# Table lines read as upper halves of words, both choices on VectorE, and the order of the first splits, in a conditioned FFN kernel

## The chip, the cores and the metric

The kernel runs on one core of one Trainium2 chip. The metric is the device time of one execution in microseconds (us).

## The reference

For each of 128 batches a 32x32 matrix is chosen from a table of 16 by an index, and applied to the channels of x (32 channels, 512 features). The result h goes through a linear layer W with bias, and through eight low-rank experts A, B of rank 16 whose sum m is added with a clamped factor; x itself is added at the end.

```python
def _L0_cond_ref(x, condition, weights):
    W = weights[condition]                       # (128, 32, 32) from a table (16, 32, 32)
    return jnp.einsum('bct,bcd->bdt', x, W)

def _L0_ffn_ref(x, W, b, A, B, p_scores):        # x here is the result above
    z = jnp.einsum('bsd,od->bso', x, W) + b
    u = jnp.einsum('bsd,edr->ebsr', x, A)
    m = jnp.einsum('ebsr,ero,e->bso', u, B, p_scores)
    norm_z = jnp.linalg.norm(z, axis=-1, keepdims=True)
    norm_m = jnp.linalg.norm(m, axis=-1, keepdims=True)
    gamma = jnp.minimum(C_CLAMP * norm_z / (norm_m + EPS), 1.0)
    return z + gamma * m

x = x + _L0_ffn_ref(_L0_cond_ref(x, itok_B_0_15, L0_cond_weights), ...)
```

## The kernel before

**Tiling.** The 4096 rows of x (batch and channel) are 32 tiles of 128 rows, four batches each, and a step handles two tiles, j = 0 and 1; there are 16 steps. For each tile TensorE computes h transposed (`mix_channels`, L550: four f32 matmuls of 128 columns, eight records in the trace, with the tile of x as weights and the block-diagonal `mix[j]` moving), then z = h W (`product_z`, twelve matmuls of 512 columns), u = A h for both tiles (`product_u`, twelve of 256 columns) and m = u B (`product_m`, three of 512). W, A, B, h and u each stand as a high part in the fast f32 format and a low part that holds the rest: the product is hi x hi + hi x lo + lo x hi. ScalarE makes the high parts (`w_hi`, `ht_hi`, `a_hi`, `b_hi`), VectorE subtracts them from the source for the low parts (`w_lo`, `ht_lo`, `a_lo`, `b_lo`).

**Order.** Each engine has its program written out by hand, with semaphores between them; an engine takes its own instructions in that order. `pairs` (L200) runs steps 0 and 1 unrolled, the middle ones in a loop, the last two unrolled. In step 0 TensorE runs `mix_channels` for both tiles, `first_product_z` (L594: all hi x hi for four slices k of W, then all with `w_lo`, then all with `ht_lo`), `product_u`, and then the h of step 1's first tile, z of tile 1, m of tile 0, and so on.

**The matrices of the blocks.** From step 1 on, GpSimd fetches the matrix rows of each tile by an indirect DMA (`gather`, L272) with indices in `mix_index`, and spreads them into `mix[j]` (`spread_next`). Step 0 takes another way. The whole table is loaded as lines (`lines`, L221, 128 partitions x 4 x 32). It is split into three bf16 parts, so that bf16 matmuls can pick lines from it without loss: ScalarE casts the high part (L343), and VectorE in `split_lines` (L450) takes the rest (L452), casts the middle part (L455) and subtracts for the low part (L457). `choice[j]` is a 0/1 matrix of bf16, 128 x 4 x 128, that says which line of the table each row of tile j takes; it is a product of `line_is` and `cond_is`, made for tile 0 on VectorE (L438) and for tile 1 on GpSimd (L290). TensorE multiplies four slices of `choice[j]` with the three parts (L584, 96 columns each), for both tiles, and VectorE adds the three parts (`first_spread`, L462) and spreads them into `mix[j]` (L467). The index cast (`mix_index`, L443) stands between VectorE's choice and `split_lines`; GpSimd's first two gathers wait for it.

**Dummy matmuls.** TensorE runs matmuls on a zeroed tile `warm` that nobody reads: two of 512 columns at the start, four of 512 (L577) ahead of the wait for the table's parts, and two of 128 (L590) behind both tiles' choices.

**Queues.** ScalarE issues the four loads of W (L328, one slice k each), then waits for `lines`. SyncE issues the index, `lines`, x tiles 0 and 1 (L216) and the scores; it then waits for the last slice of W (L228) and issues A (L229), x tile 0 of step 1, B, the bias and x tile 1 of step 1. ScalarE's order after the loads is: high part of the lines, W slices 0 and 1, h tile 0, W slices 2 and 3, h tile 1, A, B. VectorE's order after the lines is: `first_spread` 0 and 1, W slices 0 to 3, h tiles 0 and 1, A, B scaled, B's low part, then the loop's `add_bias`.

Of the kernel before, what the change touches and what calls it, by code (L numbers as in the profile page):

```python
# [9 lines left out]
ALU = mybir.AluOpType  # L10
# [11 lines left out]
def adaln_ffn(nc, x, cond, cond_w, w_t, bias, a_t, b_lora, p_scores, out):  # L22
# [26 lines left out]
    with ExitStack() as ctx:  # L49
# [34 lines left out]
        line_rest = sb("line_rest", [P, per_row, chan])  # L84
        line_parts = sb("line_parts", [P, per_row, PARTS, chan], BF16)
# [67 lines left out]
        rest_done = sem("rest_done")  # L153
        middle_done = sem("middle_done")
        low_done = sem("low_done")
# [38 lines left out]

        def wait_freed(eng, freed, count):

            if not (isinstance(count, int) and count == 0):
                eng.wait_ge(freed, count)
# [15 lines left out]
        def _(sp):  # L214
# [14 lines left out]
            sp.dma_start(a_raw[:, :, :], a_t.rearrange("(k p) r -> p k r", p=P)).then_inc(a_in, 16)  # L229
# [26 lines left out]
        def _(pool):  # L256
# [21 lines left out]
            def spread_next(s, pair, par, j):  # L278
# [8 lines left out]
            pool.wait_ge(block_set, nbatch)  # L287
            pool.wait_ge(line_is_done, 1)
            pool.wait_ge(cond_is_done, 1)
            nc.gpsimd.tensor_tensor(choice[1][:, :, :, :], line_is[:, :, :].unsqueeze(2)  # L290
                                    .to_broadcast([P, per_row, nbatch, chan]),
                                    cond_is[:, 1, :].unsqueeze(1).unsqueeze(3)
                                    .to_broadcast([P, per_row, nbatch, chan]), ALU.mult).then_inc(choice_done[1], 1)
# [30 lines left out]
        def _(act):  # L324
# [15 lines left out]
            for k in range(K):  # L340
                load_w(k)
            act.wait_ge(lines_in, 16)
            nc.scalar.copy(line_parts[:, :, 0, :], lines[:, :, :]).then_inc(high_done, 1)  # L343
            for k in range(K // 2):
                split_w(k)
            split_ht(0, 0)
            for k in range(K // 2, K):
                split_w(k)
# [55 lines left out]
        def _(dve):  # L404
# [10 lines left out]
            for n in range(nbatch):  # L415
# [22 lines left out]
            nc.vector.tensor_tensor(choice[0][:, :, :, :], line_is[:, :, :].unsqueeze(2)  # L438
                                    .to_broadcast([P, per_row, nbatch, chan]),
                                    cond_is[:, 0, :].unsqueeze(1).unsqueeze(3)  # L440
                                    .to_broadcast([P, per_row, nbatch, chan]), ALU.mult).then_inc(choice_done[0], 1)
# [7 lines left out]

            def split_lines():  # L450
                dve.wait_ge(high_done, 1)
                nc.vector.tensor_tensor(line_rest[:, :, :], lines[:, :, :], line_parts[:, :, 0, :], ALU.subtract)\  # L452
                    .then_inc(rest_done, 1)
                dve.wait_ge(rest_done, 1)
                nc.vector.tensor_copy(line_parts[:, :, 1, :], line_rest[:, :, :]).then_inc(middle_done, 1)  # L455
                dve.wait_ge(middle_done, 1)
                nc.vector.tensor_tensor(line_parts[:, :, 2, :], line_rest[:, :, :], line_parts[:, :, 1, :],  # L457
                                        ALU.subtract).then_inc(low_done, 1)
# [12 lines left out]
            split_lines()  # L471
            for j in range(TILES):
                first_spread(j)
            for k in range(K):
                split_w(k)
            for j in range(TILES):
                split_ht(j, 0)
# [71 lines left out]
        def _(pe):  # L549
# [29 lines left out]
            pe.wait_ge(middle_done, 1)  # L579
            pe.wait_ge(low_done, 1)  # L580
            for j in range(TILES):
                pe.wait_ge(choice_done[j], 1)
                for i in range(per_row):
                    last = nc.tensor.matmul(m_ps[j][:, 0:PARTS * chan],  # L584
                                            choice[j][:, i, :, :].rearrange("p n c -> p (n c)"),
                                            line_parts[:, i, :, :].rearrange("p a d -> p (a d)"),
                                            start=(i == 0), stop=(i == per_row - 1))
                last.then_inc(chosen[j], 1)
            for at in range(2):
                nc.tensor.matmul(z_ps[0][:, 0:P], warm[:, at * P:(at + 1) * P], warm[:, 0:P], start=True, stop=True)  # L590
# [3 lines left out]
            def first_product_z():  # L594
                pe.wait_ge(ht_hi_done[0], 1)
                rows_0 = slice(0, P)
                for k in range(K):
                    pe.wait_ge(w_hi_done, k + 1)
                    nc.tensor.matmul(z_ps[0][:, :], ht_hi[:, k, rows_0], w_hi[:, k, :],
                                     start=(k == 0), stop=False)  # L600
                for k in range(K):
                    pe.wait_ge(w_lo_done, k + 1)
                    nc.tensor.matmul(z_ps[0][:, :], ht_hi[:, k, rows_0], w_lo[:, k, :],
                                     start=False, stop=False)
                pe.wait_ge(ht_lo_done[0], 1)
                for k in range(K):
                    last = nc.tensor.matmul(z_ps[0][:, :], ht_lo[:, k, rows_0], w_hi[:, k, :],  # L607
                                            start=False, stop=(k == K - 1))
                last.then_inc(z_done[0], 1)

            def step(s, pair, par, has_next, has_after_next):
# [18 lines left out]
                def product_u():  # L630
                    pe.wait_ge(ht_hi_done[1], s + 1)
                    pe.wait_ge(ht_lo_done[1], s + 1)
                    if isinstance(s, int) and s == 0:
                        pe.wait_ge(a_hi_done, 1)
                        for k in range(K):
                            nc.tensor.matmul(u_ps[:, :], a_hi[:, k, :], ht_hi[:, k, :], start=(k == 0), stop=False)
                            nc.tensor.matmul(u_ps[:, :], a_hi[:, k, :], ht_lo[:, k, :], start=False, stop=False)
# [5 lines left out]
                        return  # L643
                    pe.wait_ge(a_lo_done, 1)
# [66 lines left out]
```

## Time and profile before

| | us |
|---|---|
| median of 3 runs | 179.24 |
| lowest, highest | 179.18, 179.46 |
| profiled execution, its own time | 179.22 |
| its span in the trace | 177.4 |

| engine | busy us | share of the span |
|---|---|---|
| TensorE, matmul | 169.2 | 95% |
| TensorE, weight load | 144.0 | 81% |
| VectorE | 96.6 | 54% |
| GpSimd | 90.7 | 51% |
| ScalarE | 75.1 | 42% |

How to read the rows further on: PE is TensorE's matmuls and PEld its weight loads, DVE VectorE, ACT ScalarE, POOL GpSimd, SP SyncE; a q behind the name is the engine's queue side, where DMAs are issued. L12 is line 12 of the kernel. Times are microseconds from the start of the span. A name such as `z_ps<-w_hi,ht_hi` is output and inputs without buffer numbers. Matmuls are pipelined: the ends that the trace gives contain the drain, so that starts tell the pace.

### The profile page before, as it was taken

The numbers are of one execution on the slowest core, as the hardware profiler recorded it, in microseconds if no ns is written. First come the engines' busy times: TensorE is split into PE (matmuls) and PEld (weight loads), VectorE is DVE, ScalarE is ACT, GpSimd is POOL, SyncE is SP. The second block draws the span as 40 slices with busy tenths as digits, with TensorE's granted clock in tenths as the row PEclk, the third lists the DMA queues.
The fourth block names the chain that finished last, engine by engine and source line by source line (L and its number), as shares of the span: only waits on it lengthen the run. The fifth ranks groups of instructions, "written<-read, shape, count | busy, mean of one in ns | idle before, by whom it ended". The sixth has DMA issues, their size and how long they took to land.

```text
span 177.4 us, 3305 instructions
## 1 busy us (share of the span) xinstructions
PE 169.2 (95%) x950; PEld 144.0 (81%) x950; DVE 96.6 (54%) x238; ACT 75.1 (42%) x248; POOL 90.7 (51%) x133
## 2 busy tenths in 40 slices
PE   6799999999999999999999999999999999999980
PEld 1679898888889888888889888888988888898850
DVE  6675473845546274645627373553738454462734
ACT  4154633336363433536353343636333353634341
POOL 6543757275573817466481737557272755622112
PEclk9999999999999999999999999999999999999999
DMA  5580242343323233332315233133423333330203
GB/s 180 204 255 34 70 177 68 118 129 90 109 84 142 67 134 110 118 106 79 118 67 173 71 118 122 63 121 71 170 67 118 122 98 92 98 136 4 102 16 118
DMA packets 12000, 19.25 MB, mean 109 GB/s; under 512 B 1785, under 2 KB 3162, under 8 KB 11994
## 3 DMA queue, kind: packets, MB, share of 16 engines
q1 hardware_dynamic: 10314, 17.50, 30.0%
q10 hardware_dynamic: 720, 1.18, 1.9%
q0 software_dynamic: 960, 0.49, 1.2%
q8 instruction: 3, 0.05, 0.2%
q14 instruction: 3, 0.02, 0.0%
HBM read 10.78 MB, written 8.39 MB: 108 GB/s over the span
## 4 chain that ended last, share of the span: by engine, by line
PE 85%; issue 5%; DVE 3%; ACT 2%; DMA 1%; POOLq 1%; POOL 1%; DVEq 0%; SPq 0%
PE h_ps L555 16%; PE z_ps L621 15%; PE z_ps L625 15%; PE z_ps L623 15%; PE u_ps L648 4%; PE u_ps L647 4%; PE m_ps L661 4%; PE u_ps L646 4%; PE m_ps L659 4%; PE m_ps L660 4%; DMA lines<-in_cond_w 1%; DVE w_lo L447 1%; POOL resid L315 1%; POOLq L49 1%; PE z_ps L607 1%
## 5 line engine op out<-in xcount | busy, mean ns | idle before, releaser
L315 POOL TENSOR_TENSOR resid<-z_sb,x_sb 128x512 f32<-128x512 f32 x32 | 41.0, 1282 | 71.1 <-DVE z_sb L496 71.1
L360 ACT ACTIVATE z_squares<-z_sb 128x512 f32<-128x512 f32 x32 | 20.2, 630 | 87.5 <-DVE z_sb L496 87.5
L621 PE MATMUL z_ps<-w_hi,ht_hi 128*128 128x512 f32 x124 | 50.3, 406 | 0.0
L623 PE MATMUL z_ps<-w_lo,ht_hi 128*128 128x512 f32 x124 | 49.0, 395 | 0.0
L625 PE MATMUL z_ps<-w_hi,ht_lo 128*128 128x512 f32 x124 | 48.9, 395 | 0.0
L555 PE MATMUL h_ps<-mix,x_sb 128*128 128x128 f32 x256 | 34.9, 282 | 0.3 <-DVE mix L467 0.3
L555 PEld LDWEIGHTS h_ps<-mix,x_sb 128*128 128x128 f32 x256 | 33.5, 198 | 1.9 <-issue 0.5
L496 DVE TENSOR_TENSOR z_sb<-z_ps,bias_all 128x512 f32<-128x512 f32 x32 | 22.0, 686 | 21.2 <-PE z_ps L625 21.1
L273 POOL DMA_INDIRECT mix_row<-in_cond_w,index_now x28 | 27.5, 981 | 6.4 <-issue 5.3
L625 PEld LDWEIGHTS z_ps<-w_hi,ht_lo 128*128 128x128 f32 x124 | 23.3, 188 | 5.7
L623 PEld LDWEIGHTS z_ps<-w_lo,ht_hi 128*128 128x128 f32 x124 | 23.3, 188 | 4.9
L621 PEld LDWEIGHTS z_ps<-w_hi,ht_hi 128*128 128x128 f32 x124 | 23.3, 188 | 4.9
L518 DVE SCALAR_TENSOR_TENSOR out_sb<-m_ps,gam,resid 128x512 f32<-128x512 f32 x31 | 23.3, 751 | 2.2
L408 DVE TENSOR_TENSOR ht_lo<-h_ps,ht_hi 128x512 fp32r<-128x512 f32 x32 | 21.9, 685 | 2.5 <-ACT ht_hi L337 2.5
L337 ACT CAST ht_hi<-h_ps 128x512 fp32r<-128x512 f32 x32 | 18.4, 574 | 4.0 <-PE h_ps L555 4.0
L365 ACT ACTIVATE m_squares<-m_ps 128x512 f32<-128x512 f32 x32 | 18.9, 590 | 1.9 <-PE m_ps L661 1.9
L502 DVE TENSOR_SCALAR gam<-m_norm 128x1 f32<-128x1 f32 x32 | 4.8, 149 | 26.4 <-ACT m_norm L375 26.4
L648 PE MATMUL u_ps<-ht_hi,a_lo 128*128 128x256 f32 x60 | 16.8, 279 | 0.0
L646 PE MATMUL u_ps<-ht_hi,a_hi 128*128 128x256 f32 x60 | 16.7, 279 | 0.0
L647 PE MATMUL u_ps<-ht_lo,a_hi 128*128 128x256 f32 x60 | 16.7, 279 | 0.0
L524 DVE TENSOR_TENSOR ut_lo<-u_ps,ut_hi 128x256 fp32r<-128x256 f32 x16 | 6.8, 425 | 16.8 <-ACT ut_hi L380 16.8
L283 POOL TENSOR_TENSOR mix<-own_block,mix_row 128x128 f32<-128x128 f32 x30 | 13.9, 466 | 3.9 <-PE h_ps L555 2.7
(81 smaller groups left out, 177.5 us busy)
## 6 DMA issues: line engine op xcount, KB each, us to landing
x_sb<-in_x SPq DMA_DIRECT2D x32, 256.0 KB, 2.7
out<-out_sb SPq DMA_DIRECT2D x31, 256.0 KB, 2.0
w_raw<-in_w_t ACTq DMA_DIRECT2D x4, 256.0 KB, 4.0
mix_row<-in_cond_w,index_now POOLq DMA_INDIRECT x28, 2.7
a_raw<-in_a_t SPq DMA_DIRECT2D x1, 256.0 KB, 3.0
b_raw<-in_b_lora SPq DMA_DIRECT2D x1, 256.0 KB, 4.7
bias_all<-in_bias SPq DMA_DIRECT2D x1, 256.0 KB, 4.9
out<-out_sb SPq DMA_DIRECT2D x1, 128.0 KB, 1.8
```

Source lines behind the costliest of these rows:

```text
L273: nc.gpsimd.indirect_dma_start(out=mix_row[par][j][:, :], out_offset=None, in_=mix_rows, in_offset=bass.IndirectOffsetOnAxis(ap=index, axi ...
L315: nc.gpsimd.tensor_tensor(resid[j][:, :], z_sb[j][:, :], x_sb[par][j][:, :], ALU.add)\
L408: nc.vector.tensor_tensor(ht_lo[:, :, at], h_ps[j][:, :, :], ht_hi[:, :, at].bitcast(F32), ALU.subtract).then_inc(ht_lo_done[j], 1)
L496: nc.vector.tensor_tensor(z_sb[j][:, :], z_ps[j][:, :], bias_all[:, :], ALU.add)\
L518: nc.vector.scalar_tensor_tensor(out=out_sb[j][:, :], in0=m_ps[j][:, :], scalar=gam[j][:, 2:3], in1=resid[j][:, :], op0=ALU.mult, op1=ALU. ...
L555: last = nc.tensor.matmul(h_ps[j][:, k, :], x_sb[par][j][:, k * P:(k + 1) * P], mix[j][:, :, :], start=True, stop=True)
L621: nc.tensor.matmul(z_ps[j][:, :], ht_hi[:, k, rows_j], w_hi[:, k, :], start=(k == 0), stop=False)
L623: nc.tensor.matmul(z_ps[j][:, :], ht_hi[:, k, rows_j], w_lo[:, k, :], start=False, stop=False)
L625: last = nc.tensor.matmul(z_ps[j][:, :], ht_lo[:, k, rows_j], w_hi[:, k, :], start=False, stop=(k == K - 1))
L646: nc.tensor.matmul(u_ps[:, :], a_hi[:, k, :], ht_hi[:, k, :], start=(k == 0), stop=False)
L647: nc.tensor.matmul(u_ps[:, :], a_hi[:, k, :], ht_lo[:, k, :], start=False, stop=False)
L648: last = nc.tensor.matmul(u_ps[:, :], a_lo[:, k, :], ht_hi[:, k, :], start=False, stop=(k == K - 1))
```

## The change

- The table's parts are no longer bf16 tiles. Part 0 is a full copy of the lines (still ScalarE, L343), part 1 is the lines minus their own upper halves, part 2 is part 1 minus its upper half; all are kept as 32-bit words, and TensorE reads the upper 16 bits of each word as bf16 (`upper`), with a step of two elements. VectorE's chain is two subtractions in place of a subtraction, a cast and a subtraction, and the first of them waits for the load itself, not for ScalarE.
- Both choices are made on VectorE: choice 0, the two subtractions, choice 1, and then the index cast. GpSimd makes none.
- TensorE runs one dummy of 256 columns behind each tile's choice matmuls, in place of two of 128 behind both.
- ScalarE splits slices 0 to 2 of W ahead of h tile 0, and slice 3 behind it.
- VectorE splits W slices 0 and 1, h tile 0, W slices 2 and 3, h tile 1.
- `first_product_z` takes hi x hi, then `ht_lo`, then `w_lo`; in step 0 `product_u` takes all `ht_hi` with `a_hi` first and waits for `ht_lo` of tile 1 behind them.
- A is loaded from ScalarE's queue behind the four slices of W, without a wait; SyncE's queue has one load less ahead of x, B, bias and x.

```diff
--- before.py
+++ after.py
@@ -81,8 +81,7 @@
         lines = sb("lines", [P, per_row, chan])
-        line_rest = sb("line_rest", [P, per_row, chan])
-        line_parts = sb("line_parts", [P, per_row, PARTS, chan], BF16)
+        line_parts = sb("line_parts", [P, per_row, PARTS, chan])
         line_off = sb("line_off", [P, per_row, chan], I32)
@@ -150,9 +149,7 @@
         high_done = sem("high_done")
-        rest_done = sem("rest_done")
-        middle_done = sem("middle_done")
-        low_done = sem("low_done")
+        rest_done = slots(sem, "rest_done", PARTS - 1)
         chosen = slots(sem, "chosen", TILES)
@@ -192,6 +189,10 @@
 
+        def upper(ap):
+
+            return ap.bitcast(BF16).rearrange("p a (d h) -> p a d h", h=2)[:, :, :, 1]
+
         def wait_freed(eng, freed, count):
@@ -226,7 +227,6 @@
             sp.wait_ge(w_in[K - 1], 16)
-            sp.dma_start(a_raw[:, :, :], a_t.rearrange("(k p) r -> p k r", p=P)).then_inc(a_in, 16)
             load_x(1, 1, 0)
@@ -284,13 +284,6 @@
 
-            pool.wait_ge(block_set, nbatch)
-            pool.wait_ge(line_is_done, 1)
-            pool.wait_ge(cond_is_done, 1)
-            nc.gpsimd.tensor_tensor(choice[1][:, :, :, :], line_is[:, :, :].unsqueeze(2)
-                                    .to_broadcast([P, per_row, nbatch, chan]),
-                                    cond_is[:, 1, :].unsqueeze(1).unsqueeze(3)
-                                    .to_broadcast([P, per_row, nbatch, chan]), ALU.mult).then_inc(choice_done[1], 1)
             pool.wait_ge(mix_index_done, 1)
@@ -339,13 +332,13 @@
                 load_w(k)
+            act.dma_start(a_raw[:, :, :], a_t.rearrange("(k p) r -> p k r", p=P)).then_inc(a_in, 16)
             act.wait_ge(lines_in, 16)
             nc.scalar.copy(line_parts[:, :, 0, :], lines[:, :, :]).then_inc(high_done, 1)
-            for k in range(K // 2):
+            for k in range(K - 1):
                 split_w(k)
             split_ht(0, 0)
-            for k in range(K // 2, K):
-                split_w(k)
+            split_w(K - 1)
             split_ht(1, 0)
@@ -435,10 +428,26 @@
             dve.wait_ge(cond_is_done, 1)
-            nc.vector.tensor_tensor(choice[0][:, :, :, :], line_is[:, :, :].unsqueeze(2)
-                                    .to_broadcast([P, per_row, nbatch, chan]),
-                                    cond_is[:, 0, :].unsqueeze(1).unsqueeze(3)
-                                    .to_broadcast([P, per_row, nbatch, chan]), ALU.mult).then_inc(choice_done[0], 1)
+
+            def choose(j):
+                nc.vector.tensor_tensor(choice[j][:, :, :, :], line_is[:, :, :].unsqueeze(2)
+                                        .to_broadcast([P, per_row, nbatch, chan]),
+                                        cond_is[:, j, :].unsqueeze(1).unsqueeze(3)
+                                        .to_broadcast([P, per_row, nbatch, chan]), ALU.mult).then_inc(choice_done[j], 1)
+
+            def split_lines(at):
+                if at == 0:
+                    dve.wait_ge(lines_in, 16)
+                else:
+                    dve.wait_ge(rest_done[at - 1], 1)
+                left = lines[:, :, :] if at == 0 else line_parts[:, :, at, :]
+                nc.vector.tensor_tensor(line_parts[:, :, at + 1, :], left, upper(left), ALU.subtract)\
+                    .then_inc(rest_done[at], 1)
+
+            choose(0)
+            for at in range(PARTS - 1):
+                split_lines(at)
+            choose(1)
             dve.wait_ge(index_summed, 1)
@@ -446,16 +455,6 @@
                                         ALU.subtract).then_inc(w_lo_done, 1)
-
-            def split_lines():
-                dve.wait_ge(high_done, 1)
-                nc.vector.tensor_tensor(line_rest[:, :, :], lines[:, :, :], line_parts[:, :, 0, :], ALU.subtract)\
-                    .then_inc(rest_done, 1)
-                dve.wait_ge(rest_done, 1)
-                nc.vector.tensor_copy(line_parts[:, :, 1, :], line_rest[:, :, :]).then_inc(middle_done, 1)
-                dve.wait_ge(middle_done, 1)
-                nc.vector.tensor_tensor(line_parts[:, :, 2, :], line_rest[:, :, :], line_parts[:, :, 1, :],
-                                        ALU.subtract).then_inc(low_done, 1)
 
@@ -468,13 +467,14 @@
 
-            split_lines()
             for j in range(TILES):
                 first_spread(j)
-            for k in range(K):
+            for k in range(K // 2):
                 split_w(k)
-            for j in range(TILES):
-                split_ht(j, 0)
+            split_ht(0, 0)
+            for k in range(K // 2, K):
+                split_w(k)
+            split_ht(1, 0)
             dve.wait_ge(a_hi_done, 1)
@@ -576,18 +576,18 @@
             pe.wait_ge(high_done, 1)
-            pe.wait_ge(middle_done, 1)
-            pe.wait_ge(low_done, 1)
+            for at in range(PARTS - 1):
+                pe.wait_ge(rest_done[at], 1)
             for j in range(TILES):
                                             choice[j][:, i, :, :].rearrange("p n c -> p (n c)"),
-                                            line_parts[:, i, :, :].rearrange("p a d -> p (a d)"),
+                                            upper(line_parts[:, i, :, :]),
                                             start=(i == 0), stop=(i == per_row - 1))
                 last.then_inc(chosen[j], 1)
-            for at in range(2):
-                nc.tensor.matmul(z_ps[0][:, 0:P], warm[:, at * P:(at + 1) * P], warm[:, 0:P], start=True, stop=True)
+                nc.tensor.matmul(z_ps[0][:, 0:2 * P], warm[:, j * P:(j + 1) * P], warm[:, 0:2 * P],
+                                 start=True, stop=True)
             for j in range(TILES):
@@ -598,13 +598,12 @@
                                      start=(k == 0), stop=False)
+                pe.wait_ge(ht_lo_done[0], 1)
+                for k in range(K):
+                    nc.tensor.matmul(z_ps[0][:, :], ht_lo[:, k, rows_0], w_hi[:, k, :], start=False, stop=False)
                 for k in range(K):
                     pe.wait_ge(w_lo_done, k + 1)
-                    nc.tensor.matmul(z_ps[0][:, :], ht_hi[:, k, rows_0], w_lo[:, k, :],
-                                     start=False, stop=False)
-                pe.wait_ge(ht_lo_done[0], 1)
-                for k in range(K):
-                    last = nc.tensor.matmul(z_ps[0][:, :], ht_lo[:, k, rows_0], w_hi[:, k, :],
+                    last = nc.tensor.matmul(z_ps[0][:, :], ht_hi[:, k, rows_0], w_lo[:, k, :],
                                             start=False, stop=(k == K - 1))
@@ -629,11 +628,12 @@
                     pe.wait_ge(ht_hi_done[1], s + 1)
-                    pe.wait_ge(ht_lo_done[1], s + 1)
                     if isinstance(s, int) and s == 0:
                             nc.tensor.matmul(u_ps[:, :], a_hi[:, k, :], ht_hi[:, k, :], start=(k == 0), stop=False)
+                        pe.wait_ge(ht_lo_done[1], 1)
+                        for k in range(K):
                             nc.tensor.matmul(u_ps[:, :], a_hi[:, k, :], ht_lo[:, k, :], start=False, stop=False)
@@ -641,6 +641,7 @@
                         return
+                    pe.wait_ge(ht_lo_done[1], s + 1)
                     pe.wait_ge(a_lo_done, 1)
```

## Rows read from the trace of the kernel before

**Rows 1.** The page: busy time of the engine, and the chain that ended last, by line.
```profile
PE 169.2 (95%) x950; PEld 144.0 (81%) x950; DVE 96.6 (54%) x238; ACT 75.1 (42%) x248; POOL 90.7 (51%) x133
...
PE h_ps L555 16%; PE z_ps L621 15%; PE z_ps L625 15%; PE z_ps L623 15%; PE u_ps L648 4%; PE u_ps L647 4%; PE m_ps L661 4%; PE u_ps L646 4%; PE m_ps L659 4%; PE m_ps L660 4%; DMA lines<-in_cond_w 1%; DVE w_lo L447 1%; POOL resid L315 1%; POOLq L49 1%; PE z_ps L607 1%
```

**Rows 2.** Busy time by stretch: stretch, its us, then each engine's busy us (count).
```profile
13.42:172.10 158.68, 158.68 (x901) 136.97 (x899) 84.66 (x202) 68.62 (x235) 82.44 (x113) 1.00 0.31 100
172.10:177.40 5.30, 0.00 (x0) 0.00 (x0) 2.79 (x8) 1.26 (x6) 1.27 (x1) 0.97 0.28 99
```

**Rows 3.** The chain that ended last, in order: start us, us, what.
```profile
1.17 2.55 DMA lines<-in_cond_w
...
6.95 2.06 PE h_ps L555 x8
...
14.99 0.89 PE h_ps L555 x8
...
16.59 0.23 PE z_ps L621
```

**Rows 4.** Timeline, 2.7 to 7.3 us: start, us, engine, line, operation, [idle before].
```profile
2.84 1.89 PE L577 MATMUL z_ps<-warm 128*128 128x512 bf16 x4
3.04 0.69 DVE L438 TENSOR_TENSOR choice<-line_is,cond_is 128x512 bf16<-128x512 bf16 x1
3.12 1.51 POOL L290 TENSOR_TENSOR choice<-line_is,cond_is 128x512 bf16<-128x512 bf16 x1 [0.77 <-DVE cond_is L433]
...
4.07 0.71 DVE L452 TENSOR_TENSOR line_rest<-lines,line_parts 128x128 f32<-128x128 f32 x1 [0.24 <-ACT line_parts L343]
...
5.64 0.80 PE L584 MATMUL m_ps<-line_parts,choice 128*128 128x96 bf16 x8 [0.91 <-DVE line_parts L457]
6.15 0.26 DVE L462 TENSOR_REDUCE mix_row<-m_ps 128x32 f32<-128x96 f32 x1 [0.77 <-PE m_ps L584]
...
6.51 0.29 DVE L467 TENSOR_TENSOR mix<-own_block,mix_row 128x128 f32<-128x128 f32 x1
...
6.95 0.76 PE L555 MATMUL h_ps<-mix,x_sb 128*128 128x128 f32 x2 [0.30 <-DVE mix L467]
```

**Rows 5.** Timeline of TensorE in two narrow windows around 9.7 and 10.1 us.
```profile
9.43 0.56 PE L555 MATMUL h_ps<-mix,x_sb 128*128 128x128 f32 x2
...
9.82 0.50 PE L555 MATMUL h_ps<-mix,x_sb 128*128 128x128 f32 x3
```

**Rows 6.** DMA: x issues, x tile 0, tile 1; W issues, W2, W3; gathers; A.
```profile
1.60 0.90 SPq L216 DMA_DIRECT2D x_sb<-in_x  x2
...
DMA to landing us min/median/max: 4.7/4.7/4.7
...
DMA to landing us min/median/max: 5.3/5.3/5.3
...
0.80 1.84 ACTq L328 DMA_DIRECT2D w_raw<-in_w_t  x4
...
DMA to landing us min/median/max: 4.9/4.9/4.9
...
DMA to landing us min/median/max: 5.4/5.4/5.4
...
mix_row<-in_cond_w,mix_index POOLq DMA_INDIRECT x2, 2.6
...
a_raw<-in_a_t SPq DMA_DIRECT2D x1, 256.0 KB, 3.0
```

**Rows 7.** Timeline, 9 to 15.9 us, of ScalarE, VectorE, TensorE, VectorE.
```profile
9.03 0.59 ACT L337 CAST ht_hi<-h_ps 128x512 fp32r<-128x512 f32 x1 [3.96 <-PE h_ps L555]
...
11.65 1.28 DVE L408 TENSOR_TENSOR ht_lo<-h_ps,ht_hi 128x512 fp32r<-128x512 f32 x2
...
12.39 1.20 PE L607 MATMUL z_ps<-w_hi,ht_lo 128*128 128x512 f32 x4
...
15.22 0.68 DVE L496 TENSOR_TENSOR z_sb<-z_ps,bias_all 128x512 f32<-128x512 f32 x1
```

## The prediction

> **What bounds the kernel now.** I read the page first: TensorE is busy 95% of the span and carries 85% of the chain that ended last; the only transfer on that chain is the table's load [rows 1]. Then the busy time by stretch: from 13.42 us, where the first product u begins, TensorE is busy 158.68 of 158.68 us until 172.10, and the last 5.30 us are the epilogue on the other engines [rows 2]. So the span is the start of that u, plus 158.7, plus 5.3: 177.4 us. Around the span lie 179.22 - 177.4 = 1.8 us; the profiled execution stands at the median of the runs, 179.24. Everything in the diff lies ahead of 13.42 us, and nothing in the loop changes. The question is only how much earlier u starts, and whether anything late then opens a gap.
>
> The chain before 13.42 has five stages [rows 3, 4]: the table lands at 3.71 (1.17 + 2.55); its split takes ScalarE's copy and three VectorE steps; the eight choice matmuls start at 5.64; sum and spread on VectorE end at 6.80, and h starts at 6.95; h, the W and h splits and twelve z matmuls follow.
>
> **TensorE's speed.** The first eight h matmuls take 2.06 us on the chain, the same eight later 0.89 [rows 3]. Their starts are 0.21 us apart up to 9.64 and 0.11 from 9.82 on [rows 5]: the clock rises from 1.2 to 2.4 GHz at about 9.8 us, with twelve and a half of the sixteen h matmuls done. Before that the engine's four dummy matmuls ended at 4.73, it idled 0.91 us to 5.64, and from there it had one gap of 0.30 ahead of h [rows 4]. (The granted clock reads 1.00 in that stretch, so here the spacing decides.)
>
> **Part by part.**
> (1) *The split of the table.* ScalarE's copy and three VectorE steps, the first of them 0.71 us, become two subtractions straight from the loaded words, since the upper half of a word needs no rounding. One 128x128 operation of two operands is 0.29 us on VectorE in the mix, but 0.71 in the first split, which ran while GpSimd's choice (3.12 to 4.63) was still on [rows 4]. I take 0.29, since no GpSimd tensor operation is left beside it, and keep 0.71 for the range. Two of them from 3.77 on end at about 4.37; at 0.71 each, at 5.2. The Trainium skill, "SBUF — State Buffer", section "SBUF: two separate sides", says that VectorE with two SBUF inputs and a reading GpSimd operation lock each other out of a shared port pair for a whole instruction. The trace agrees: the 0.71 us one ended 0.15 us after GpSimd's 1.51. By that rule 0.29 holds, without it 0.71 could.
> (2) *The choices.* choice 0 stays at 3.04 to 3.73, ready as the lines land. choice 1 leaves GpSimd and starts behind the splits at about 4.3; at 0.69 us it ends at 5.0. Queued behind it on VectorE are the index cast, some 1.3 us later than before (it stood right behind choice 0), and the first sum. Behind the index wait GpSimd's two gathers, which take 2.6 us to land [rows 6]: issued from 5.1 and 6.6 on, they are there by 9.9 even with half a microsecond more. The mixes that use them are wanted by TensorE at 14.2 at the earliest, or 12.5 in the fastest case below: covered.
> (3) *Choice matmuls and dummies.* TensorE's four dummies end at 4.73, drain included [rows 4]; matmuls overlap by the drain, so tile 0's four start at about 4.6 instead of 5.64; the sum could start 0.51 later as before (5.64 to 6.15), at 5.15, and VectorE is free by then. Spread 0.36 later, mix 0 done at 5.81, h possible at 5.96. Tile 1's matmuls start at 5.15, behind one 256-column dummy (0.2 us at this clock); the other dummy ends at about 5.8. Neither delays h.
> (4) *The next late one is x.* x tile 0 was issued at 1.60 and landed 4.7 us later, at 6.3; tile 1 at 7.4; W3 at 7.6 [rows 6]. Before, 6.3 was hidden behind 6.95. Now h waits for x instead: start at about 6.37, a gain of 0.58, not 0.99. The other 0.4 us of the table's savings are lost there. Nothing ahead of x0 in its queue changes, so I take its landing as it was; half a microsecond either way is in the range.
> (5) *Third W split ahead of h on ScalarE.* W2, third of the four issues between 0.80 and 2.64, landed 4.9 us after its own, at 6.6 [rows 6]; its split takes 0.6, as h's of the same size does, and ScalarE idled 3.96 us before h's split [rows 7]. So it costs nothing, and takes one split from between h's two. If W2 were split later than the end of h's tile 0 (6.37 + 2.06 = 8.4), it would hold up h's own split; it has 1.2 us.
> (6) *Order of VectorE and of z.* Before, h's low part waited behind all four W splits: ht_lo started at 11.65, and the last four z matmuls at 12.39 [rows 4, 7]. A z matmul adds 0.233 us to the chain [rows 3], twelve of them 2.8 us; from the end of h (9.82 + 3 x 0.11 = 10.15 [rows 5]) that gives 12.96, and u started at 13.42. The stall is 0.46 us. With ht_lo 0 after two W splits, and z taking hi-hi, lo-hi, hi-lo, each product finds its operand: ht_lo 0 at 9.7 (wanted 10.8), w_lo 3 at 11.0 (wanted 12.4), ht_lo 1 at 11.5, a_lo at 12.1 (wanted after 12.65). All 0.46 goes.
> (7) *A on W's queue.* A no longer waits for W3 at SyncE but follows it on ScalarE's queue: one more issue there of 0.46 us (1.84 / 4), from 2.64 to 3.1, while ScalarE waits for the table until 3.71. A then lands between W3's 7.6 and its former place, 3.0 us after W3 (10.6) [rows 6], and is wanted at about 10.5. It competes with x tile 1 at most; that lands at 7.4 and is wanted only at 8.4. The four transfers behind A on SyncE's queue (x, B, bias, x) each move up a place, about a microsecond; so the first bias add (15.22 [rows 7]), which stands behind B's split on VectorE, moves up at least as far as u does.
>
> **The sum.** h starts 0.58 earlier. If the clock still rises at 9.8, the head start is spent at the slow rate: 0.58 / 0.213 = 2.7 more h matmuls are done by then, each worth 0.11 at full rate, 0.30 us. With the stall: 0.30 + 0.46 = 0.76. Median 179.24 - 0.76 = **178.5 us**.
>
> **The rivals.**
> *A. The clock rises a step earlier.* TensorE's idle time between the dummies and h was 0.91 + 0.30 us; by (3) and (4) it becomes about 0.1 and 0.5, and between 2.84 and 6.4 the engine is fuller. If that is enough for the clock to rise at around 6.4, h takes 0.89 for each tile: h 0 done at 7.5, h 1 waits for x1 (7.4) and is done at 8.4. Then ScalarE and VectorE set the pace: h split 7.6 to 8.2, W3 split to 8.7, z from 8.2 to 11.05, u at 11.05 to 11.1. That is 2.35 earlier: 176.9 us. For it: the gaps shrink. Against it: a gap of 0.5 us is left ahead of h, and before, a first stretch with one idle spell of 0.9 did not do.
> *B. The rise moves with h.* If it follows the start of the work rather than a time of its own, the whole 0.58 is kept: 0.58 + 0.46 = 1.04, 178.2 us. The Trainium skill, "TensorE: Matmul & The Clock Gate", Part 1, says that the monitor's window is free-running and doesn't reset when a kernel starts. By that, A or the forecast is right and B is not; no trace of before alone can show it.
> *C. The table path gains nothing.* Strided 16-bit reads at 0.71 us in both splits, choice 1 at 0.69 ahead of the first sum: mix 0 done at 6.7, h at 6.85. The stall's 0.46 stays, plus 0.05: 178.7. If in addition x0 lands half a microsecond later, h starts where it did or later, and 178.9 is left.
> *D. The clock rises later.* The work ahead of h is packed differently; if the rise is put off past 9.8, each microsecond of it costs half a microsecond. From 1.5 us of delay the gain of 0.76 is used up; if it comes only where u started before, at 13.4, the time is 178.5 + 3.6 / 2 = 180.3 us. This is the slower side; against it speaks that from 6.4 on TensorE is busier than before.
> *E. The new wait is elsewhere*: late W3, late A, or VectorE's longer queue takes back 0.3 to 0.7 us: 178.8 to 179.2.
>
> **Chances.** Forecast 0.42, A 0.27, B 0.12, C 0.08, D 0.05, E 0.06. A measurement tells some 0.2% (0.36 us) from no change. Faster: forecast, A, B, most of C: 0.87; same 0.07; slower 0.06. Range: from A with 0.2 us to spare, 176.7, to 179.0, which takes in C and half of E and leaves D out.
>
> **What would show it.** Page after: the chain should go through x's transfer instead of the table's splits; h's first start near 6.4, idle ahead of it ended by DMA x_sb; VectorE's two line splits near 0.29 each; the spacing of h's matmuls changing at 9.8 (forecast), 6.4 (A) or 9.2 (B); z's twelve matmuls without a gap and u at 12.65 (forecast), 11.1 (A) or 12.4 (B); 158.7 + 5.3 us behind it, unchanged. What would make the prediction wrong: an x landing that moves, a clock rise elsewhere, a gap in the first step of the loop because B's low part, or the first bias add, comes later than the earlier u wants it.

## The result and the profile after

The changed kernel takes 177.53 us against 179.28 in the same session: ratio 0.9904, 95% interval 0.9887 to 0.9921. In a second session (e5 below) it was 177.98 against 179.43, 0.9934, 0.9907 to 0.9962. The direction was right and the range held it; the size, 1.75 and 1.45 us, is 2.3 and 1.9 times the 0.76 forecast.

The chain that ended last (start us, us, what), to be laid beside [rows 3]:

```profile
2.06 5.71 DMA x_sb<-in_x
7.77 0.04 issue
7.81 1.16 PE h_ps L555 x8
8.97 0.94 PE z_ps L599 x4
9.91 0.93 PE z_ps L603 x4
10.84 0.94 PE z_ps L606 x4
11.78 0.47 PE u_ps L634 x4
```

and the timeline of the same stretch, to be laid beside [rows 4]:

```profile
2.83 1.89 PE L577 MATMUL z_ps<-warm 128*128 128x512 bf16 x4
3.77 0.29 DVE L444 TENSOR_TENSOR line_parts<-lines 128x128 f32<-128x128 f32 x1
4.10 0.29 DVE L444 TENSOR_TENSOR line_parts<-line_parts 128x128 f32<-128x128 f32 x1
4.30 0.69 DVE L433 TENSOR_TENSOR choice<-line_is,cond_is 128x512 bf16<-128x512 bf16 x1
4.64 0.48 PE L584 MATMUL m_ps<-line_parts,choice 128*128 128x96 bf16 x4
5.96 1.29 PE L555 MATMUL h_ps<-mix,x_sb 128*128 128x128 f32 x8
6.51 0.62 ACT L325 CAST w_hi<-w_raw 128x512 fp32r<-128x512 f32 x1 [1.41 <-DMA w_raw<-in_w_t]
7.29 0.58 ACT L330 CAST ht_hi<-h_ps 128x512 fp32r<-128x512 f32 x1 [0.15 <-PE h_ps L555]
```

The table has left the chain; x tile 1's landing stands there instead. The eight matmuls of the first h tile take 1.29 us from the first start to the last end, where they took 2.06 before: the clock rose at 6.3 us, not at 9.8. From the first u on nothing has changed but its start; the stretch behind it is, within 0.1 us, as long as in [rows 2]:

```profile
11.70:170.40 158.70, 158.69 (x901) 136.89 (x899) 84.53 (x201) 68.58 (x235) 82.38 (x113) 1.00 0.30 101
170.40:175.70 5.30, 0.00 (x0) 0.00 (x0) 2.80 (x8) 1.25 (x6) 1.27 (x1) 0.80 0.28 99
```

u starts at 11.62 instead of 13.42, 1.80 us earlier. The first line is from the kernel before, the others from the changed one:

```profile
10.08 1.18 PE L599 MATMUL z_ps<-w_hi,ht_hi 128*128 128x512 f32 x4
...
8.73 1.18 PE L599 MATMUL z_ps<-w_hi,ht_hi 128*128 128x512 f32 x4
...
11.62 0.64 PE L634 MATMUL u_ps<-ht_hi,a_hi 128*128 128x256 f32 x4
```

Of the 1.80 us, 1.35 lie ahead of z, which starts at 8.73 instead of 10.08. From z's start to u's it is now 2.89 us instead of 3.34: the other 0.45 are the stall inside z, which is gone.

### The profile page after: what moved, and what is told of

The parts are those of the page before. It is cut to its first block, busy times and chain, and to the rows that moved or that the text cites. A ratio compares the mean times of both kernels' runs of the same rounds, so it can differ in the third digit from the quotient of the medians.

```text
span 175.7 us, 3303 instructions
## 1 busy us (share of the span) xinstructions
PE 168.2 (96%) x950; PEld 143.1 (81%) x950; DVE 96.8 (55%) x238; ACT 75.4 (43%) x248; POOL 88.9 (51%) x132
## 4 chain that ended last, share of the span: by engine, by line
PE 86%; issue 5%; DMA 3%; ACT 1%; POOLq 1%; POOL 1%; DVE 1%; SPq 1%; DVEq 0%
PE z_ps L620 15%; PE z_ps L624 15%; PE z_ps L622 15%; PE h_ps L555 15%; PE u_ps L647 4%; PE u_ps L649 4%; PE m_ps L661 4%; PE m_ps L660 4%; PE u_ps L648 4%; PE m_ps L662 4%; DMA x_sb<-in_x 3%; POOL resid L308 1%; POOLq L49 1%; PE z_ps L599 1%; PE z_ps L606 1%
## 5 line engine op out<-in xcount | busy, mean ns | idle before, releaser
L555 PE MATMUL h_ps<-mix,x_sb 128*128 128x128 f32 x256 | 34.0, 276 | 0.7 <-DMA x_sb<-in_x 0.6
L555 PEld LDWEIGHTS h_ps<-mix,x_sb 128*128 128x128 f32 x256 | 32.4, 192 | 2.5 <-DMA x_sb<-in_x 0.8
```

The source lines that it names most:

```text
L555: last = nc.tensor.matmul(h_ps[j][:, k, :], x_sb[par][j][:, k * P:(k + 1) * P], mix[j][:, :, :], start=True, stop=True)
```

## The experiments

Each row gives the times of one kernel, over n executions; one execution of each has a trace. Rise is where the trace's record of TensorE's clock steps from 1.2 to 2.4 GHz. (The record begins there; the views print 1.00 where it has nothing, so a 1.00 ahead of the rise says nothing, and the spacing of the matmuls shows the same step.) x0 and x1 are the landings of the first two x tiles (us), the ratio is to the kernel before in the same session. The times of one kernel spread here by up to 2.6 us, so the range stands beside the median, and two kernels whose intervals overlap are not told apart by them.

| kernel | n | median (range) | ratio, 95% interval | rise | x0, x1 | first h, first u |
|---|---|---|---|---|---|---|
| before | 4 | 179.28 (179.18-179.46) | 1 | 9.8 | 6.3, 7.3 | 6.95, 13.42 |
| changed, first session | 4 | 177.53 (177.48-177.81) | 0.9904, 0.9887-0.9921 | 6.3 | 5.3, 7.8 | 5.96, 11.62 |
| e5 changed again | 12 | 177.98 (177.40-179.82) | 0.9934, 0.9907-0.9962 | 6.4 | 7.5, 8.8 | 7.50, 12.65 |
| e3 order alone | 10 | 179.55 (178.57-181.00) | 1.0005, 0.9980-1.0031 | 11.8 | 6.5, 7.4 | 6.95, 13.89 |
| e9 order and A | 12 | 179.37 (178.72-180.83) | 0.9988, 0.9969-1.0007 | 13.6 | 7.5, 8.9 | 7.51, 15.03 |
| e15 order, A, six dummies | 12 | 178.09 (177.44-179.56) | 0.9939, 0.9911-0.9966 | 11.1 | 6.6, 8.4 | 6.95, 13.60 |
| e16c the same again | 3 | 177.82 (177.59-178.14) | 0.9922, 0.9896-0.9947 | 7.2 | 5.3, 8.1 | 7.05, 11.91 |
| e17c the same again | 2 | 177.93 (177.90-177.95) | 0.9919, 0.9890-0.9948 | 5.8 | 5.3, 8.3 | 6.85, 12.15 |
| e1 six dummies alone | 10 | 179.55 (178.60-180.00) | 0.9997, 0.9978-1.0016 | 11.0 | 7.2, 8.5 | 7.23, 13.70 |
| e4 table alone | 7 | 178.81 (177.93-180.05) | 0.9983, 0.9950-1.0017 | 7.5 | 6.1, 7.1 | 6.12, 12.37 |
| e10 table and A | 7 | 178.03 (177.62-179.09) | 0.9938, 0.9916-0.9961 | 5.8 | 6.5, 8.1 | 6.49, 12.08 |
| e6 table and order | 12 | 178.80 (177.68-179.72) | 0.9957, 0.9933-0.9981 | 6.7 | 5.1, 7.3 | 5.93, 11.22 |
| e14 e6 with B on W's queue | 6 | 177.75 (177.49-178.90) | 0.9920, 0.9894-0.9947 | 5.2 | 5.1, 7.8 | 5.88, 11.86 |
| e2 changed, two long dummies | 8 | 178.66 (177.65-180.22) | 0.9961, 0.9923-1.0000 | 10.1 | 6.8, 7.6 | 6.85, 13.07 |
| e7 changed, none behind choices | 8 | 178.76 (178.07-179.20) | 0.9951, 0.9932-0.9970 | 4.8, down 8.2, up 11.6 | 6.5, 8.0 | 6.58, 13.39 |
| e8 changed, W3 on SyncE | 6 | 177.64 (177.35-179.09) | 0.9913, 0.9883-0.9943 | 6.0 | 6.5, 7.7 | 6.51, 11.61 |
| e11 x ahead of W | 8 | 178.43 (178.10-178.93) | 0.9954, 0.9938-0.9969 | 6.7 | 3.5, 6.6 | 5.89, 13.12 |
| e12 and B early | 6 | 178.45 (178.35-178.75) | 0.9955, 0.9939-0.9970 | 8.4 | 3.6, 5.3 | 6.03, 12.62 |
| e13 and h's splits first | 6 | 177.46 (177.30-178.26) | 0.9902, 0.9880-0.9923 | 6.4 | 3.5, 5.1 | 5.95, 11.51 |

### Which part brings the gain

Two facts stand ahead of all comparisons. In the 92 executions beside these experiments the kernel before never took less than 178.82 us. The changed kernel took 177.40 to 178.46 us in nine of e5's twelve executions and 179.50 to 179.82 in the other three; so the change gives a short time mostly, not always.

The theory after the result: the clock's earlier rise carries the gain, and the table's part brings the rise because it fills TensorE's pause ahead of the choices. The rivals: the earlier h by itself; the new order.

e3 has only my step 6, e4 only the table's part with its dummies, e9 order and A without the table, e10 the changed kernel with the old order. The edit of e3 and e9 against the kernel before (e10 takes the same lines back out of the changed kernel; e4 takes these and A's out):

```diff
-            for k in range(K // 2):     # ScalarE
+            for k in range(K - 1):
                 split_w(k)
             split_ht(0, 0)
-            for k in range(K // 2, K):
-                split_w(k)
+            split_w(K - 1)
...
-            for k in range(K):          # VectorE
+            for k in range(K // 2):
                 split_w(k)
-            for j in range(TILES):
-                split_ht(j, 0)
+            split_ht(0, 0)
+            for k in range(K // 2, K):
+                split_w(k)
+            split_ht(1, 0)
...                                      # TensorE: z and the first u as in the change
+            act.dma_start(a_raw[:, :, :], a_t.rearrange("(k p) r -> p k r", p=P)).then_inc(a_in, 16)   # e9 alone
```

> The kernel before with only the order of the splits on ScalarE and VectorE and of the z and u products changed. My step 6: the stall of 0.46 us ahead of the last z matmuls goes, the clock rises at 9.8 as before, u at 12.96, 178.8 us. If the stall only moves (late w_lo 3 or a_hi), 179.1 to 179.3 us.

> The kernel before with only the table's part: split by upper halves, both choices on VectorE, a dummy behind each; old order of splits and products, A on SyncE's queue. If this part alone brings the early rise: h from 6.0, rise at 6.3, h 1 by x's landing (7.3 to 7.8) done at 8.3 to 8.7, ht_lo 0 last at 10.4, u at 11.5 to 11.9: 177.3 to 177.8 us, nearly the whole gain. If the new order is needed to use the early rise, 178.2 us or more.

> The kernel before with the new order of splits and products and with A on W's queue, but the old path of the table. If the early rise of the clock hangs on the table's part, it rises at 9 to 12.5 us here, h starts at 6.95 or later, and nothing behind can gain much: u between 12.8 and 13.9, 178.8 to 179.5 us on the median. If order and queue carry the gain: 178.0 to 178.3 us.

> The changed kernel with only the order of splits and products put back: new table, A on W's queue. If the new order's 0.46 us is worth having once the clock is early: 178.3 to 178.6 us against 178.0 in the session before. If late x and the clock bind first and the order only fills their shade: 178.0 us, the same.

The order alone gives nothing that can be told from no change, where I had 0.46 us, and nothing with A either. With the table and A it adds nothing that can be told: 178.03 without (e10), 177.98 with it (e5), in two sessions. The table alone gives 0.5 on the median, but its interval includes 1; with A on W's queue it gives 1.25, clear of no change. In e3's and e9's traces z ran without the old stall, but the clock rose at 11.8 and 13.6:

```profile
6.95 3.75 PE L556 MATMUL h_ps<-mix,x_sb 128*128 128x128 f32 x16 [0.30 <-DVE mix L466]
10.36 1.82 PE L600 MATMUL z_ps<-w_hi,ht_hi 128*128 128x512 f32 x4
12.02 1.10 PE L604 MATMUL z_ps<-w_hi,ht_lo 128*128 128x512 f32 x4
```

(e3, timeline of TensorE: four z matmuls take 1.82, nearly all of it ahead of the rise, and the next four 1.10.)

With the old order an early rise is partly lost. In e4 the clock rose at 7.5, and from z's start (8.62) to u's (12.37) it took 3.75 us, where the new order takes 2.89. e4's chain goes through VectorE's low parts there:

```profile
9.12 1.56 DVE w_lo L457 x2
10.68 0.61 DVE ht_lo L402
...
11.33 1.20 PE z_ps L606 x4
```

In e10's trace, where x came later, the same stretch took 3.06 us.

### The clock by itself

e1 and e15 take the kernel before and fill the pause with two more long dummies; h can't start earlier. e15 has the new order and A on W's queue as well; e16c and e17c are the same kernel as e15. e2 and e7 take dummies away from the changed kernel.

```diff
-WARM_UP_TABLE = 4
+WARM_UP_TABLE = 6          # e1, e15, e16c, e17c; 2 in e2
...
-                nc.tensor.matmul(z_ps[0][:, 0:2 * P], warm[:, j * P:(j + 1) * P], warm[:, 0:2 * P],   # e7
-                                 start=True, stop=True)
```

> The kernel before with six long dummy matmuls instead of four ahead of the table's parts; nothing else. They fill the 0.9 us in which TensorE idled ahead of the choice matmuls, and h can start no earlier. If filling is what lets the clock rise at 6.3 us instead of 9.8: h from 6.95 at full rate, done at 8.9; then the W splits of the old order bind (w_hi 3 at 9.6, w_lo 3 at 10.5, ht_lo 0 at 11.2), u at about 12.1 instead of 13.4, 177.9 to 178.1 us. If the rise follows the start of h or needs something else, nothing moves: rise at 9.8, 179.2 us, or a little more if the dummies run into the choices.

> The kernel before with the new order and A on W's queue (179.37 us on the median) and with six long dummies instead of four: TensorE's idle time ahead of the choices is filled, h starts no earlier than 6.95. If the clock is what the table's part brings: rise at 7 to 10 instead of 9.8 to 13.6, u at 12.2 to 13, 178.0 to 178.6 us. If the earlier start of h is needed: 179.2 us or more.

> The kernel of the run with new order, A ahead, six dummies and the old table, once more, for its trace. If its times near 177.5 us come from an early rise alone: h at 6.95 as before, the clock up at 6 to 8, u at 11.4 to 12.0. If the trace shows 177.5 us with a rise at 9 or later, the clock is not the cause.

> The same kernel a second time, since the rise differs from run to run: a rise at 6 to 8 goes with 177.4 to 178.2 us, one at 10 to 12 with 179.4 us or more.

> The changed kernel with two long dummy matmuls instead of four ahead of the table's parts. h still starts at 5.95. If the fuller TensorE made the clock rise at 6.3, the 0.85 us taken away here put it back to about 9.7: h 0 done at 8.2, h 1 at 9.8, u at 12.5, 178.4 us. If the rise comes with the earlier h or on its own, 177.5 us stays.

> The changed kernel without the dummy matmul behind each tile's choice matmuls. TensorE then idles 0.2 us ahead of tile 1's choices and 0.7 us ahead of h instead of 0.1 to 0.5. If the dummies are what lets the clock rise early: rise mostly at 9 to 12, median 0.4 to 0.8 us above the changed kernel in the same session. If the earlier choice matmuls alone close the gap that mattered: the same within 0.2 us.

On the times, e15 to e17c (0.9939, 0.9922, 0.9919) lie clear of e9 (0.9988), e15 by a hair, and e9 differs from them by the two dummies alone. e16c shows how. The first line is from e15, the others are e16c's timeline of TensorE:

```profile
6.95 3.75 PE L556 MATMUL h_ps<-mix,x_sb 128*128 128x128 f32 x16 [0.31 <-DVE mix L466]
...
2.93 2.74 PE L578 MATMUL z_ps<-warm 128*128 128x512 bf16 x6
5.73 0.80 PE L585 MATMUL m_ps<-line_parts,choice 128*128 128x96 bf16 x8
7.05 2.22 PE L556 MATMUL h_ps<-mix,x_sb 128*128 128x128 f32 x16 [0.31 <-DVE mix L466]
9.03 1.18 PE L600 MATMUL z_ps<-w_hi,ht_hi 128*128 128x512 f32 x4
11.91 0.64 PE L635 MATMUL u_ps<-ht_hi,a_hi 128*128 128x256 f32 x4
```

With the old table path and h at 7.05, 0.1 later than before, sixteen h matmuls take 2.22 instead of e15's 3.75 us, u starts at 11.91 instead of 13.60, and this execution takes 177.82. The same program had the rise at 11.1 in e15's trace, and 179.41 us; in neither trace did TensorE wait for an x tile. So the clock is worth 1.6 us here, with the first h no earlier. e15's times fall in two groups, 177.44 to 178.15 (seven) and 179.41 to 179.56 (four), with one between. Its median met the range expected, the rise in its trace did not.

e1 missed: with the old order, rise at 11.0 in its trace, no gain on the median. Its lowest time, 178.60, is 0.6 below the lowest of the kernel before in its session (179.19), so some of it may get through. That the old order then binds, as in e4, is likely and was not seen in a trace of e1.

In e2's trace the rise came at 10.1, as expected, though x came late as well (h at 6.85); its median lies 0.7 above e5's, and e7's lies 0.8 above, but the intervals overlap. That the dummies matter rests on e9 and e15 to e17c, not on these two. In e7 the clock rose early and fell back: a line of its timeline, and the busy time by stretch (PEclk, the granted clock, third from the end).

```profile
6.58 1.16 PE L555 MATMUL h_ps<-mix,x_sb 128*128 128x128 f32 x8 [1.18 <-DMA x_sb<-in_x]
...
8.16:11.58 3.42, 3.42 (x13) 3.03 (x14) 3.09 (x5) 1.82 (x4) 2.03 (x5) 0.50 0.60 211
```

TensorE waited 1.18 us for x tile 0 at the higher level; at 8.2 it fell to 1.2 GHz and stayed there to 11.6 in spite of full work. The wait alone doesn't explain the fall: in e5 TensorE waited 1.61 us, through the rise at 6.4, and in e11 1.93 us at the higher level, and neither trace shows one. Why it fell in e7 is open; it is one trace.

### A, B and the landings

e5 is the changed kernel unaltered. e6 moves A back; e14 has B in its place.

```diff
-            act.dma_start(a_raw[:, :, :], a_t.rearrange("(k p) r -> p k r", p=P)).then_inc(a_in, 16)
+            act.dma_start(b_raw[:, :], b_lora).then_inc(b_in, 16)     # e14; in e6 B stays on SyncE
...
             sp.wait_ge(w_in[K - 1], 16)
+            sp.dma_start(a_raw[:, :, :], a_t.rearrange("(k p) r -> p k r", p=P)).then_inc(a_in, 16)
```

> The changed kernel, unaltered. The other traces have x tile 0 landing anywhere from 5.3 to 7.2 us, x tile 1 from 7.1 to 8.5, and the clock rising at 6.3 to 11.8; in the first trace of the changed kernel x tile 0 came at 5.3 and the clock at 6.3, the earliest of all. If those are draws, more runs spread: from 177.5 (rise by about 8, x tile 1 at 7.8) to 178.4 (rise at 9.6) or 179 (late x as well), median 177.8 to 178.2 us. If the gain is fixed by the program, all lie at 177.5 to 177.8.

> The changed kernel with A back on SyncE's queue behind the wait for W's last slice. In the trace of the changed kernel x tile 1 and W's last slice landed 0.4 us later than before (7.8 and 8.0), and TensorE waited 0.57 us for x tile 1. If A, queued right behind W, takes bandwidth from x tile 1: it lands at 7.3 again, and A at 10.6 becomes the next late one (a_hi at 11.2, u from 11.3): 177.2 us against 177.5. If the landings scatter on their own, x tile 1 does not change on the median and the late A costs: the same or up to 0.5 us slower than the changed kernel in the same session.

> The changed kernel with B as fifth on ScalarE's queue in A's place, and A back on SyncE's queue. With A on SyncE's queue and B behind it the median was 178.8, B landed at 13.8 and m waited 1.26 us. If B's landing was the whole cost: B at 9 here, m waits for nothing, 177.9 to 178.1 us as in the changed kernel. If A's own landing at 10.5 costs as well: u 0 to 0.4 us later, 178.2 to 178.5 us.

e5 spreads as expected and shows x tile 0 at 7.5; TensorE waits 1.61 us for it:

```profile
7.50 1.16 PE L555 MATMUL h_ps<-mix,x_sb 128*128 128x128 f32 x8 [1.61 <-DMA x_sb<-in_x]
```

In e6 u starts at 11.22, earlier than in the changed kernel's first trace, and that execution is still slower, 178.61 us against 177.53. The median is 0.82 above e5's, more than expected, though the intervals overlap. Its chain shows where the time goes:

```profile
8.48 5.28 DMA b_raw<-in_b_lora
13.79 0.50 DVE b_scaled L483
14.31 0.63 ACT b_hi L346
15.57 0.70 DVE z_sb L496
16.29 0.72 ACT z_squares L353 x2
17.01 0.27 ACT ut_hi L373
17.83 0.47 PE m_ps L660
```

B lands at 13.8, the first bias add stands behind its split, u's high part behind that, and TensorE waits 1.26 us ahead of m. e14 leaves A on SyncE and puts B on W's queue: no such wait in its trace, 177.75 us. A lands at 11.1 there, and ScalarE's split of it ends at 11.72:

```profile
11.10 0.62 ACT L344 CAST a_hi<-a_raw 128x512 fp32r<-128x512 f32 x1 [1.45 <-DMA a_raw<-in_a_t]
```

This holds u up to 11.86, by about 0.2 us (the last four z matmuls start at 10.73, and u came 0.94 behind them in the changed kernel). So what A on W's queue brings is mainly B's earlier landing, and little by A itself.

### What is left

e8 moves W3 behind the x tiles on SyncE's queue. e11 puts x tile 0 first on ScalarE's queue as well, e12 issues B behind W3, e13 takes h's splits ahead of W's.

```diff
-            for j in range(TILES):                      # SyncE, e11 to e13
-                load_x(0, 0, j)
+            load_x(0, 0, 1)
...
+            act.dma_start(x_sb[0][0][:, :], x_rows[0:P, :]).then_inc(x_in[0][0], 16)    # e11 to e13
-            for k in range(K):
+            for k in range(K - 1):                      # e8, e11 to e13
                 load_w(k)
...
+            sp.dma_start(w_raw[:, K - 1, :], w_t[(K - 1) * P:K * P, :]).then_inc(w_in[K - 1], 16)
+            sp.dma_start(b_raw[:, :], b_lora).then_inc(b_in, 16)                        # e12, e13
             sp.wait_ge(w_in[K - 1], 16)
...
-            for k in range(K - 1):                      # e13, ScalarE; VectorE: W0, h 0, W1 to W3, h 1
-                split_w(k)
+            split_w(0)
             split_ht(0, 0)
-            split_w(K - 1)
+            split_w(1)
             split_ht(1, 0)
+            for k in range(2, K):
+                split_w(k)
```

> The changed kernel with the last slice of W loaded from SyncE's queue behind both x tiles, and A as fourth on ScalarE's. The chain of the changed kernel goes through x tile 1's landing at 7.8. If the two queues share the transfer rate, less data competes with x: x tile 1 lands at 6.5 to 7, W's last slice at 8 or a little later, TensorE no longer waits between the two h tiles, u up to 0.6 us earlier: 0.3 to 0.6 us below the changed kernel in the same session. If landings scatter whatever the order, no change; if W's last slice comes later than 8.5, its split holds up z and it is slower.

> The changed kernel with x tile 0 first on ScalarE's queue, W 0 to 2 and A behind it; x tile 1 and W's last slice on SyncE's. In nine traces x tile 0 landed between 5.1 and 7.5 us and x tile 1 between 7.1 and 8.8, and h waited for one or both in seven. If that is what is left: x tile 0 lands by 4, tile 1 by 6, h starts at 5.95 in every run and runs through, u at 11 to 12, 176.9 to 177.5 us. If a later B then holds up the first m (it did by 1.26 us where it landed at 13.8), 177.3 to 178 us. If the W slices come so late that their splits bind: 178 us.

> The kernel of the run with x ahead of W, and B issued behind W's last slice on SyncE's queue without the wait. B lands by 9 to 10 instead of 11.5 to 13.8, so that the first bias add and m no longer hang on it. If B is what limits once u starts by 11.5: 0.2 to 0.6 us below the kernel without this step, 176.6 to 177.2 us. If B in front takes transfer rate from W's slices or A: the same or slower.

> The kernel with x ahead and B early, with h's splits moved ahead: ScalarE and VectorE take W slice 0, h tile 0, then the rest as it lands, and z takes both products of a slice together. Before this step h ended by 8 to 9 us but TensorE waited 0.5 to 1.9 us for h's high part, behind W slice 2 on ScalarE. If that was the bound: z starts at 8 to 9, u at 11.2 to 11.6 by W's last slice (landing 9, split 9.7, six matmuls of 0.23), 177.0 to 177.5 us against 178.45. If late W slices bind whatever the order: 178 us or more.

e8's median is 0.34 below e5's with overlapping intervals; x tile 1 landed at 7.7 against the 6.5 to 7 expected, so its reason failed. In e11 x landed at 3.5 and 6.6 and h ran through, but W's slices came late, and ScalarE had a W split ahead of h's. Its chain:

```profile
2.18 6.87 DMA w_raw<-in_w_t
9.07 0.62 ACT w_hi L325
9.69 0.49 ACT ht_hi L330
10.22 1.20 PE z_ps L600 x4
```

e12 missed its 176.6 to 177.2 us: with B at 10.2 it takes as long as e11. Its trace has z at 9.72 behind the same W split, so B was not what bound.

e13 keeps the early B and takes h's split behind W0 alone on both engines, with z's first two products taken slice by slice. z starts at 7.96, u at 11.51, and the times lie within 1 us. At 0.9902 it has the lowest ratio, not told apart from the changed kernel by the intervals.

## Why the prediction was right and wrong

Steps 1 to 3 held to 0.05 us: two line splits of 0.29, choice matmuls at 4.64, the mix done at 5.81. Of the Trainium skill's lock between VectorE and GpSimd ("SBUF — State Buffer", section "SBUF: two separate sides") both sides are now seen, and they agree with it: the first split took 0.71 beside GpSimd's choice and 0.29 without it. The operands changed as well, but the old third step, a subtraction of the same size behind GpSimd's end, had taken 0.29 too.

Step 4 named the right next wait and the wrong tile. x tile 0 landed at 5.3, not 6.3, and h started at 5.96 instead of 6.37; tile 1 came at 7.8 instead of 7.4, and TensorE waited 0.56 us. Taking one trace's landings as fixed was the fault: over the kernels that load it as the kernel before does, x0 lies between 5.1 and 7.5. That x tile 0 came a microsecond early in the first trace was luck; in e5's it came at 7.5.

The term that was mis-sized is the first of the sum, 0.30 us for h under a clock that rises at 9.8. With the rise at 6.3 it measured 1.35. Rival A, the earlier rise, is what came; it had a chance of 0.27 against the forecast's 0.42. Its 176.9 us had x tile 1 at 7.4 and z from 8.2, which can't be: TensorE takes h tile 1 first, and that ended at 8.4. With x tile 1 at 7.8 and z behind h, its own 2.85 us for z put u at about 11.65, and the time at 177.5. What I had for A was in [rows 4], the pause of 0.91 us that the change fills. I weighed it and kept the rise at its old place, though one trace could not say what the 9.8 hangs on. The runs show that no single place is right: the rise moves from run to run, and with the pause filled it comes early more often.

Rival B is out: in one and the same program (e15, e16c, e17c) the clock rose at 11.1, 7.2 and 5.8 us, with h at 6.85 to 7.05. This agrees with the Trainium skill, "TensorE: Matmul & The Clock Gate", Part 1, that the monitor runs on a schedule of its own.

Step 6, the stall of 0.46 us, went in the trace (0.45), but alone the new order bought nothing that can be measured: e3's interval, 0.9980 to 1.0031, leaves the 0.46 us (0.9974) out. So it was no term of its own. Why not is open: e3's one trace has the rise at 11.8 instead of 9.8, although its TensorE does the same as before up to z. With an early rise the old order costs 0.86 us in e4's trace (3.75 against 2.89) and 0.17 in e10's, so its worth hangs on when x and W land. Step 5 held in the changed kernel (W2 split at 6.51, 0.78 us ahead of h's) and failed in e11 by the condition it named, W2 after h. Step 7 was costed at nothing and isn't: without it B lands too late once u starts at 11.2, as e6's 1.26 us show.

## What to carry to other kernels

Ahead of a dense matmul stretch, a pause of TensorE can cost more later than it lasts: here the pause was 0.91 us and the early clock worth 1.6, and two dummy matmuls in it, with the new order and A's load, gave as much as the rewritten table path with the same two. Without them (e1) the dummies gave nothing on the median. When a chain gets shorter, read the landings behind it from several traces, not one, and follow the loads that moved back relative to their new due time (here B). Repeat a comparison before believing a first size: 1.75 us became 1.45.

## What the runs showed of the hardware

- The clock's rise differs from run to run of one program: 11.1, 7.2, 5.8 us (e15, e16c, e17c). It can fall again within the start (e7: 0.50 from 8.2 to 11.6 us, behind a wait of 1.18 us), and need not (e11: no fall behind a wait of 1.93 us).
- The same load, issued at 1.60 us in each kernel with W on the other queue, landed between 5.1 and 7.5 us. Issued at 0.80 as the first of ScalarE's queue (e11 to e13), it landed at 3.5 to 3.6, and W's third slice at 8.5 to 9.0 instead of 5.9 to 8.2.
- VectorE's subtraction with a 16-bit operand of every other element took 0.29 us, as with dense ones, and TensorE's choice matmuls kept their pace on such words (four take 0.48 us with the drain, eight took 0.80 before [rows 4]).
